# A gated cross-attention block: output projection in 14 tiles from a ring of heads, batch loop unrolled, a pair of scores moved up

## The chip, the cores and the metric

The kernel runs on one core of one Trainium2 chip. The metric is the time of one execution on the device in microseconds (us); shown is the median of three runs. A core has five engines that run their own lists of instructions in the order written and wait for one another by semaphores: TensorE (PE, matmuls; its weight loads are shown as PEld), VectorE (DVE), ScalarE (ACT), GpSimd (POOL) and SyncE (SP, which issues the DMAs here).

## The reference

Eight sequences of 224 tokens of width 512 attend to 750 context rows each, and to themselves; a gated residual follows, and then a feed-forward block whose output goes through five steps of a spiking neuron. All in float32:

```python
def xattn(x, latents):                       # x: context (8, 750, 512), latents: (8, 224, 512)
    xn, ln = layernorm(x, gm, bm), layernorm(latents, gl, bl)
    q = ln @ Wq
    k, v = split(concatenate([xn, ln], axis=-2) @ Wkv, 2)
    # 8 heads of 64
    sim = einsum('bhid,bhjd->bhij', q / scale, k)
    attn = softmax(sim - max(sim))
    return heads_joined(einsum('bhij,bhjd->bhid', attn, v)) @ Wout

x = x + tanh(g_xattn) * xattn(ctx, layernorm(x))
h = square(relu(layernorm(x) @ W_fc.T))
y = h @ W_proj.T
x = x + tanh(g_ffn) * spikes(y) / 5          # five steps: mem = 0.9*mem + y - reset
```

## The kernel before

Every product is made of three matmul passes, because each float32 operand is held as two parts of the type fp32r: ACT writes the high part, DVE the rest. `PASSES` lists the three, so a product over four chunks of 128 has twelve matmuls.

One batch (a sequence) holds 974 keys in eight tiles (six of context, two of 112 latents). For a batch `b` and a pair of heads `p` (four pairs):
- `keys_queries(b, c, us)`: keys and queries of pair `c`, in two banks called `work`.
- `scores(b, p, half)`: scores of the pair, in four banks called `score`; ACT copies them into `probs` (`copy_scores`), DVE folds maxima of the banks (`folds`, tile `top`).
- `maxima`, `max_transposes`, `query_maxima`, `max_rows`, `row_maxima`: the maximum over the keys, by a transpose on PE, a reduction on DVE, a second transpose on PE (the "row transpose") and a spread on DVE, all in the bank `maxes`. `subtract(b, h)` then takes the maximum off (DVE), `exponentials(b, h)` follow on ACT, and POOL sums them (`denominators`).
- `values(b, t)`: value tile `t`, in the banks `work` in turn; ACT copies tiles 0 to 5 out (`copy_values`), and PE waits for the copy of the tile before last. Tile 6 waits for the copy of tile 5.
- `attend`, `totals`: weighted values and denominators, in the bank `heads_out`; DVE divides (`normalise`); `heads_hi` (ACT) and `heads_lo` (DVE) write the two parts of the head pair into `oT`, 224 columns.
- `out_projection(b, i)`: the product of 128 or 96 rows of `oT` with `Wout`, bank `work[i]`; `gated_residual` (DVE) adds it to the residual `xres`, which SP writes to a scratch in DRAM (`residual`).
- `transposes(b + 1, g)`, `hi_chunks`, `lo_chunks`: the normalised inputs of the next batch, transposed and split into `xT`. `variances` and `layer_norm` (ACT), `statistics` (DVE) prepare them.

The order on every engine is written out by hand in `turn` and `batch`. The body of `batch(b)` begins with value tiles 4 and 5 of `b` and ends with scores of pair 1 and value tiles 2 and 3 of `b + 1`; `turn` is its middle, with the projection of batch `b - 1`, the transposes of `b + 1` and the last scores of `b`. The first batch has a `first_turn` without a projection, and the last batch a list of its own, `last_batch`, which also begins the feed-forward block (FFN). In between, `Fori` loops run the body for batches 1 to 6 on each engine (1 to 5 on DVE). The FFN then works on four groups of tokens (512, 512, 256, 512), loaded from the scratch into `zt`; `group_transpose`, `group_hi` and `group_lo` transpose and split them into `zT`, which lies in the room of `xin`, the attention's input tiles; `zt` lies in the room of `offsets`, a small operand of the first batch.

Of the kernel before, what the change touches and what calls it, by code (L numbers as in the profile page):

```python
# [14 lines left out]
P = 128  # L15
# [36 lines left out]
def flamingo_block(nc, x, ctx_in, g_xattn, g_ffn, Wq, Wkv, Wout, gm, bm, gl, bl, WfcT, WprojT, out):  # L52
# [25 lines left out]
    OUT_ROWS = (P, L - P)  # L78
# [12 lines left out]
    assert 4 * P + 2 * CT == T and CT <= P and XS + KEYS + XO <= XW and HALF == 4 * P and D == 512  # L91
    assert 0 < LAST_TG <= TG // 2 and DC == 4 and LAST_TG % P == 0 and GROUPS == 4
# [13 lines left out]
    with keep:  # L106
# [103 lines left out]
        def group_rows(d, g):  # L210

            return d[T0[g] * P:T0[g + 1] * P, :].rearrange("(i r) d -> r i d", r=P)

# [155 lines left out]

        def tile_src(b, t):  # L370
# [29 lines left out]
        def _(sp):  # L400
# [3 lines left out]
            def load_residual(b, i):  # L404
                n = OUT_ROWS[i]
                sp.dma_start(xres[0:n, i, :], x[b, i * P:i * P + n, :]).then_inc(res_in[i], 16)
# [8 lines left out]
            def residual(b, last):  # L415

                for i in range(2):
                    sp.wait_ge(x1_done[i], b + 2)
                    n = OUT_ROWS[i]
                    rows = x1_dram.rearrange("(b r) d -> b r d", b=B)[b, i * P:i * P + n, :]  # L420
                    sp.dma_start(rows, xres[0:n, i, :]).then_inc(x1_out[i], 16)
                    sp.wait_ge(x1_out[i], b * 16 + 16)
                    if not last:
                        load_residual(b + 1, i)
# [27 lines left out]
            for i in range(2):  # L452
                load_residual(0, i)
            refill(0)
            with sp.Fori(1, NA - 1) as b:
                refill(b)
                residual(b - 1, False)

            def load_z(g):
                sp.dma_start(zt[:, 0:NT[g], :], group_rows(x1_dram, g)).then_inc(zt_in, 16)  # L460

            load_z(0)
            residual(NA - 2, False)

# [42 lines left out]
            residual(NA - 1, True)  # L507
# [17 lines left out]
        def _(pe):  # L525
# [24 lines left out]
            def keys_queries(b, c, us=range(3), first=False, after_out=False):  # L550

                cols = slice(c * P, (c + 1) * P)
                for u in us:
# [14 lines left out]
                    elif n < 2 and after_out:  # L568
                        pe.wait_ge(x1_done[n], b)
# [9 lines left out]
            def values(b, t, after_out=False, first=False):  # L579
# [3 lines left out]
                elif t < 6:  # L583
                    if after_out:
                        pe.wait_ge(x1_done[t - 4], b + 1)
# [70 lines left out]
            def out_projection(b, *parts, bank=work, behind=None):  # L656

                for i in parts:
                    if i == 0:
# [1479 lines left out]
```

## Time and profile before

| | |
|---|---|
| median of three runs | 1035.3 us (1035.04 to 1035.96) |
| the profiled execution's own time | 1036.59 us |
| its span, first to last instruction | 1034.8 us |
| PE (matmul) busy | 1020.8 us, 99% |
| DVE busy | 717.4 us, 69% |
| ACT busy | 576.1 us, 56% |
| POOL busy | 310.9 us, 30% |
| mean granted clock of PE | 0.998 of full speed |

The rows further down are from this one profiled execution. In a timeline each row is one instruction, or a few that follow each other in the same form: start and duration in us, engine, line of the kernel before, operation, `out<-in`, shapes, and `x` with their number. In brackets stands the idle time of the engine just before and what ended it. A busy PE is modelled from starts, so distances between starts are safer than durations.

### The profile page before, as it was taken

The page shows a single profiled execution, that of the slowest core. Times are in us where ns is not written, and L with a number is a line of the kernel's source. Part 1 is how long each engine was busy: PE and PEld are TensorE (multiplying, and loading weights), DVE is VectorE, ACT ScalarE, POOL GpSimd, SP SyncE. Part 2 cuts the span into 40 slices and gives each one's busy share as a digit, 9 for nine tenths or more (in the row PEclk, how much of TensorE's full clock was granted, in tenths as well). Part 3 has the DMA queues.
Part 4 walks back from the last instruction along what each step waited for, and adds up shares of the span by engine and source line. Part 5 has one row for each costly group of instructions (what it writes and reads, how often), then busy time and mean ns, then how long its engine had stood idle before and what let it go on. Part 6 is the DMA issues. An engine that isn't in the chain of part 4 may idle for free.

```text
span 1034.8 us, 18568 instructions
## 1 busy us (share of the span) xinstructions
PE 1020.8 (99%) x6887; PEld 836.3 (81%) x6887; DVE 717.4 (69%) x1155; ACT 576.1 (56%) x1117; POOL 310.9 (30%) x289
## 2 busy tenths in 40 slices
PE   6999999999999999999999999999999999999998
PEld 5878778878877887887877787777788888998888
DVE  6599988887997897888799687879434323343342
ACT  5668476567457647656745764466546433455520
POOL 5444543445335344344533534344000000000000
PEclk9999999999999999999999999999999999999999
DMA  6402001200300300120030020132430000200111
GB/s 199 137 1 78 1 1 37 78 1 0 113 0 0 111 2 0 39 73 0 0 113 0 0 76 0 36 93 61 150 122 21 1 1 21 102 1 21 41 61 42
DMA packets 32231, 47.53 MB, mean 46 GB/s; under 512 B 2617, under 2 KB 11849, under 8 KB 32185
## 3 DMA queue, kind: packets, MB, share of 16 engines
q1 hardware_dynamic: 32132, 46.87, 14.6%
q8 instruction: 30, 0.49, 0.2%
q14 instruction: 16, 0.13, 0.0%
q10 hardware_dynamic: 53, 0.04, 0.0%
HBM read 39.56 MB, written 7.34 MB: 45 GB/s over the span
## 4 chain that ended last, share of the span: by engine, by line
PE 95%; DVE 3%; DMA 1%; issue 1%; ACT 0%; SPq 0%; DVEq 0%
PE work L531 40%; PE work L690 14%; PE score L703 14%; PE heads_out L640 10%; PE score L614 9%; PE score L546 2%; PE heads_out L652 1%; PE score L960 1%; PE work L857 1%; DVE top L1502 1%; DMA vals<-in_L_xattn_Wkv 1%; DVE on L1586 1%; DVE probs L1538 1%; PE maxes L627 0%; PE heads_out L531 0%
## 5 line engine op out<-in xcount | busy, mean ns | idle before, releaser
L2017 POOL TENSOR_TENSOR dsum<-dsum,probs 128x448 f32<-128x448 f32 (+1 forms) x186 | 220.5, 1185 | 14.6
L531 PE MATMUL work<-wv,xT 128*128 128x512 f32 (+2 forms) x768 | 185.8, 397 | 0.5 <-DVE kst L1551 0.5
L531 PEld LDWEIGHTS work<-wv,xT 128*128 128x128 f32 (+2 forms) x768 | 137.8, 183 | 37.5 <-issue 2.3
L531 PE MATMUL work<-xT,wk 128*128 128x512 f32 (+3 forms) x708 | 166.8, 387 | 0.0
L690 PE MATMUL work<-zT,wf 128*128 128x512 f32 (+1 forms) x768 | 164.1, 364 | 0.0
L1099 ACT ACTIVATE probs<-score 128x448 f32<-128x448 f32 (+2 forms) x256 | 119.2, 549 | 69.7 <-PE score L614 69.7
L690 PEld LDWEIGHTS work<-zT,wf 128*128 128x128 f32 x768 | 131.5, 189 | 23.0 <-issue 0.7
L531 PEld LDWEIGHTS work<-xT,wk 128*128 128x128 f32 x708 | 129.3, 188 | 24.5 <-DVE qst L1556 0.4
L1538 DVE TENSOR_TENSOR probs<-probs,maxes 128x1792 f32<-128x1792 f32 x64 | 128.4, 2017 | 1.1
L2014 POOL TENSOR_TENSOR dsum<-probs 128x448 f32<-128x448 f32 x31 | 35.7, 1150 | 275.8 <-ACT probs L1105 275.8
L703 PE MATMUL score<-hT,wp 128*128 128x512 f32 (+1 forms) x576 | 117.4, 354 | 0.0
L1677 DVE TENSOR_TENSOR hT<-h,hT 128x512 fp32r<-128x512 f32 (+1 forms) x48 | 29.1, 607 | 123.3 <-ACT hT L1234 123.2
L2022 POOL TENSOR_TENSOR rstd<-ve,halfneg 128x4 f32<-128x4 f32 (+1 forms) x22 | 25.3, 1149 | 283.3 <-ACT ve L1205 201.3
L703 PEld LDWEIGHTS score<-hT,wp 128*128 128x128 f32 x576 | 96.0, 189 | 14.9
L614 PEld LDWEIGHTS score<-qst,kst 64*128 64x128 f32 (+2 forms) x1536 | 87.7, 181 | 21.4 <-issue 21.2
L1104 ACT ACTIVATE probs<-probs 128x1344 f32<-128x1344 f32 x64 | 85.7, 1339 | 32.1 <-DVE probs L1538 32.1
L1222 ACT ACTIVATE relu<-work 128x512 f32<-128x512 f32 (+1 forms) x64 | 34.7, 543 | 122.6 <-PE work L690 122.4
L640 PE MATMUL heads_out<-probs,vals 128*64 128x224 f32 (+1 forms) x992 | 100.8, 355 | 0.0
L614 PE MATMUL score<-qst,kst 64*128 64x224 f32 (+2 forms) x1536 | 99.8, 275 | 0.0
L640 PEld LDWEIGHTS heads_out<-probs,vals 128*64 128x64 f32 (+1 forms) x992 | 68.2, 136 | 27.7 <-issue 5.5
L1502 DVE TENSOR_TENSOR top<-score,top 112x448 f32<-112x448 f32 (+1 forms) x128 | 72.2, 618 | 13.7 <-ACT probs L1099 13.2
L1551 DVE SCALAR_TENSOR_TENSOR kst<-work,shift,kst 128x224 fp32r<-128x224 f32 (+4 forms) x93 | 48.7, 551 | 24.8 <-ACT kst L1131 13.9
(209 smaller groups left out, 1336.4 us busy)
## 6 DMA issues: line engine op xcount, KB each, us to landing
xin<-in_ctx SPq DMA_DIRECT2D x28, 256.0 KB, 4.0
neuron<-in_L_ffn_W_fc SPq DMA_DIRECT2D x16, 256.0 KB, 3.1
neuron<-in_L_ffn_W_proj SPq DMA_DIRECT2D x16, 256.0 KB, 3.2
xin<-in_ctx SPq DMA_DIRECT2D x14, 238.0 KB
xin<-in_x SPq DMA_DIRECT2D x14, 224.0 KB, 6.9
zt<-x_scratch SPq DMA_DIRECT2D x3, 1024.0 KB, 5.4
fin<-x_scratch SPq DMA_DIRECT2D x3, 1024.0 KB, 5.6
out<-fin SPq DMA_DIRECT2D x10, 256.0 KB, 2.1
```

Source lines behind the costliest of these rows:

```text
L531: mm = pe.matmul(bank, lhs(i, k), rhs(j, k), start=(n == 0), stop=(n == len(passes) * chunks - 1))
L614: mm = pe.matmul(score[0:ROWS[t], 2 * (k % 2) + e, t % 2 * L:(t % 2 + 1) * L], kst[rows, s, i, AT[t]:AT[t] + ROWS[t]], qst[rows, s, j, :], ...
L640: mm = pe.matmul(bank[e * DH:(e + 1) * DH, 0:L], vals[0:ROWS[t], t, h * DH:(h + 1) * DH], probs[0:ROWS[t], h % 4, t * L:(t + 1) * L], star ...
L690: mm = pe.matmul(up_bank(j)[:, 0:n], wf[:, w, j, k * P:(k + 1) * P], zT[:, a_, k, 0:n], start=(m == 0 and k == 0), stop=(m == len(PASSES) ...
L703: mm = pe.matmul(score[:, d, 0:n], wp[:, w, j, d * P:(d + 1) * P], h_part(g, j, a_)[:, 0:n], start=(j == 0 and m == 0), stop=(j == FC - 1 ...
L1099: act.activation(probs[0:r, (2 * p + e) % 4, 2 * k * L:(2 * k + 2) * L], score[0:r, 2 * (k % 2) + e, 0:2 * L], ACT.Copy).then_inc(s_copied, 1)
L1104: act.activation(probs[:, h % 4, 0:CTX_TILES * L], probs[:, h % 4, 0:CTX_TILES * L], ACT.Exp)
L1502: dve.tensor_tensor(top[0:r, e, :], score[0:r, 2 * (k % 2) + e, 0:2 * L], other, ALU.max).then_inc(top_done, 1)
L1538: dve.tensor_tensor(v, v, row.to_broadcast([P, TILES, L]), ALU.subtract).then_inc(sub_done, 1)
L1551: ins = dve.scalar_tensor_tensor(kst[:, s, 1, lo:hi], bank[:, lo - at:hi - at], shift[:, 0, c, v:v + 1], kst[:, s, 0, lo:hi].bitcast(F32), ...
L2014: pool.tensor_tensor(total, tile(0), tile(1), ALU.add).then_inc(dchain, 1)
L2017: pool.tensor_tensor(total[0:ROWS[t]], total[0:ROWS[t]], tile(t), ALU.add).then_inc(dchain if t < TILES - 1 else dsum_done, 1)
```

## The change

Batches have 224 rows, and 8 times 224 is 14 times 128. The change lets the output projection work on 14 whole tiles of 128 rows over all batches (`OUT_TILES`), not on two tiles of 128 and 96 rows per batch. For that, the heads of successive batches go into a ring of 384 columns, of which 256 are `oT` and 128 `offsets`; `ring_pieces` cuts a batch's 224 columns where the ring's storage ends. `OUT_AFTER[b]` names the tiles that are complete once batch `b - 1` is: one for `b` = 1 and 5, else two. In turn `b`, `out_projection(b, k)` does the `k`-th of these. The addresses differ from batch to batch, so the loops are unrolled into straight code. `zt` can no longer hold the first FFN tokens, since it shares room with the ring; they go into the first four tiles of `xin` (`z_in`), where `zT` will also be written, so ACT's first copy of them waits for all their transposes. Beside this, the written order moves: scores of pair 1 stand earlier, DVE's subtractions of heads 0 and 1 come after the folds of pair 1, the transposes of pair 1's maxima come earlier, and some copies and variances change places.

```diff
+    OUT_TILES = B * L // P
+    RING = 3 * P
+    OUT_AFTER = [range((b - 1) * L // P if b else 0, b * L // P) for b in range(B + 1)]
...
+        def ring(at):
+            return (oT, at) if at < 2 * P else (offsets, at - 2 * P)
+        def ring_pieces(b):
+            pieces, lo = [], 0
+            while lo < L:
+                at = (b * L + lo) % RING
+                hi = min(L, lo + (2 * P if at < 2 * P else RING) - at)
+                pieces.append((lo, hi, *ring(at)))
+                lo = hi
+            return pieces
...
             refill(0)
-            with sp.Fori(1, NA - 1) as b:
+            for b in range(1, NA - 1):
                 refill(b)
-                residual(b - 1, False)
+                residual(b)
...
+            sp.wait_ge(tr_done, NA * 2 * DC)
             load_z(0)
...
             def turn(b):
                 transposes(b + 1, 0)
-                out_projection(b - 1, 0, behind=(kq_done, b * 12 + 11))
+                out_projection(b, 0, behind=(kq_done, b * 12 + 11))
                 transposes(b + 1, 1)
                 max_transposes(b, 2)
-                out_projection(b - 1, 1, behind=(kq_done, b * 12 + 11))
-                max_rows(b, 2)
-                keys_queries(b + 1, 0, (0,), after_out=True)
+                if len(OUT_AFTER[b]) > 1:
+                    out_projection(b, 1, behind=(kq_done, b * 12 + 11))
+                    max_rows(b, 2)
+                    keys_queries(b + 1, 0, (0,), after_out=True)
+                else:
+                    keys_queries(b + 1, 0, (0,), after_out=True)
+                    max_rows(b, 2)
                 attend(b, 1)
...
             def batch(b, first=False):
                 values(b, 4)
                 values(b, 5)
+                max_transposes(b, 1)
                 keys_queries(b, 2, (2,))
-                max_transposes(b, 1)
+                max_rows(b, 1)
                 values(b, 6)
-                max_rows(b, 1)
                 values(b, 7)
...
             def heads_lo(b, p):
                 dve.wait_ge(ohi_done, b * PAIRS + (p + 1))
-                dve.scalar_tensor_tensor(oT[:, 1, p, 0:L], on32[:, :], shift[:, 2, p, 0:1],
-                                         oT[:, 0, p, 0:L].bitcast(F32), ALU.add, ALU.subtract).then_inc(o_done, 1)
+                for lo, hi, store, at in ring_pieces(b):
+                    ins = dve.scalar_tensor_tensor(store[:, 1, p, at:at + hi - lo], on32[:, lo:hi], shift[:, 2, p, 0:1],
+                                                   store[:, 0, p, at:at + hi - lo].bitcast(F32), ALU.add, ALU.subtract)
+                ins.then_inc(o_done, 1)
...
             def group_hi(g, *tiles):
                 for i in tiles:
-                    act.wait_ge(zt_mm, T0[g] + (i + 1))
+                    act.wait_ge(zt_mm, T0[1] if g == 0 else T0[g] + (i + 1))
```

How the order moves is seen best in the instructions. On PE, at the end of the first batch's body, before: the weighted values of pair 3 (`probs,vals`), value tiles 0 and 1 (`wv,xT`, 24 matmuls), the transpose of the maxima (`rmax`), the totals (`dsum,ones`), then the scores of pair 1 of the next batch (`qst,kst`) in two halves around the row transpose (`qmax`) and value tiles 2 and 3:

```order
L640 MATMUL heads_out<-probs,vals 64x224 x16
L531 MATMUL work<-wv,xT 128x512 x24
L622 MATMUL maxes<-ident,rmax 14x128
L652 MATMUL heads_out<-dsum,ones 64x224 x2
L614 MATMUL score<-qst,kst 128x224 x24
L627 MATMUL maxes<-ident,qmax 128x128
L531 MATMUL work<-wv,xT 128x512 x24
L614 MATMUL score<-qst,kst 119x224 x12
L614 MATMUL score<-qst,kst 112x224 x12
```

And the same place of the change:

```order
L668 MATMUL heads_out<-probs,vals 64x224 x16
L642 MATMUL score<-qst,kst 128x224 x24
L559 MATMUL work<-wv,xT 128x512 x24
L650 MATMUL maxes<-ident,rmax 14x128
L680 MATMUL heads_out<-dsum,ones 64x224 x2
L642 MATMUL score<-qst,kst 119x224 x12
L642 MATMUL score<-qst,kst 112x224 x12
L559 MATMUL work<-wv,xT 128x512 x12
L655 MATMUL maxes<-ident,qmax 128x128
L559 MATMUL work<-wv,xT 128x512 x12
```

The first half of the scores has moved ahead of value tiles 0 and 1, and the second half ahead of tiles 2 and 3.

On DVE, at the end of the second batch's body in the change (the body of the loop before has the row transpose's spread and one subtraction, `probs,maxes`, ahead of the first fold, `score,probs`, and a second one ahead of the other folds, `score,top`):

```order
L1538 TENSOR_TENSOR top<-score,probs 128x448 x2
L1557 TENSOR_REDUCE qmax<-maxes 14x128
L1622 RECIPROCAL on<-heads_out 128x224
L1624 TENSOR_TENSOR on<-heads_out,on 128x224
L1538 TENSOR_TENSOR top<-score,top 119x448 x2
L1538 TENSOR_TENSOR top<-score,top 112x448 x2
L1630 SCALAR_TENSOR_TENSOR oT<-on,shift,oT 128x32
L1630 SCALAR_TENSOR_TENSOR offsets<-on,shift,offsets 128x128
L1630 SCALAR_TENSOR_TENSOR oT<-on,shift,oT 128x64
L1564 STREAM_TRANSPOSE maxes<-maxes 128x448
L1574 TENSOR_TENSOR probs<-probs,maxes 128x1792 x2
```

The subtractions of heads 0 and 1 have moved behind all folds of pair 1 and behind the heads' low part, which stands here in three pieces.

On ACT, from the end of that body into the next turn in the change:

```order
L1198 ACTIVATE vals<-work 128x512
L1138 ACTIVATE probs<-probs 128x1344
L1139 ACTIVATE probs<-probs 112x448
L1198 ACTIVATE vals<-work 128x512
L1174 ACTIVATE nmu<-mv 128x4
L1176 ACTIVATE ve<-mv,eps 128x4
L1174 ACTIVATE nmu<-mv 128x4
L1178 ACTIVATE ve<-mv,eps 128x2
L1182 ACTIVATE ve<-mv,eps 128x2
L1138 ACTIVATE probs<-probs 128x1344
L1139 ACTIVATE probs<-probs 112x448
L1198 ACTIVATE vals<-work 119x512
```

After the copy of value tile 2 come the exponentials of head 0 (two instructions, `probs<-probs`), the copy of tile 3, the variances, the exponentials of head 1 and the copy of tile 4. Behind this row stand two layer norms and the copy of tile 5. Before, the last copies of scores stood between the exponentials of head 0 and the copy of tile 3, and the variances ahead of that copy.

## Rows read from the trace of the kernel before

**Rows 1.** Waits of PE, whole run: in all us, times, longest us.
```profile
PE heads_out L906 <- DMA vectors<-in_L_xattn_bl: 6.5, 1, 6.5
PE work L1016 <- DVE ysmall L1916: 0.3, 1, 0.3
```

**Rows 2.** PE by stretch: stretch, length, busy (matmuls), clock, DMA, GB/s.
```profile
109.00:195.12 86.12, 86.12 (x642) 1.00 0.12 35
195.12:281.25 86.13, 86.13 (x643) 1.00 0.11 34
```

**Rows 3.** Timeline, PE, a turn: start us, us, engine, line, operation, count.
```profile
430.05 3.00 PE L531 MATMUL work<-wo,oT 128*96 128x512 f32 x12
432.91 3.00 PE L531 MATMUL work<-xT,wk 128*128 128x512 f32 x12
443.64 1.51 PE L614 MATMUL score<-qst,kst 64*119 64x224 f32 x24
```

**Rows 4.** Timeline, DVE, the same turn.
```profile
431.31 3.02 DVE L1637 SCALAR_TENSOR_TENSOR xT<-score,gain,xT 128x238 fp32r<-128x238 f32 x8
434.24 0.74 DVE L1647 SCALAR_TENSOR_TENSOR xres<-work,gate,xres 96x512 f32<-96x512 f32 x1
434.90 0.44 DVE L1593 SCALAR_TENSOR_TENSOR oT<-on,shift,oT 128x224 fp32r<-128x224 f32 x1
442.37 1.15 DVE L1502 TENSOR_TENSOR top<-score,probs 128x448 f32<-128x448 f32 x2
```

**Rows 5.** Timeline, PE, end of one batch and start of the next.
```profile
474.19 0.27 PE L622 MATMUL maxes<-ident,rmax 128*14 128x128 f32 x1
482.18 1.52 PE L614 MATMUL score<-qst,kst 64*119 64x224 f32 x24
483.63 5.84 PE L531 MATMUL work<-wv,xT 128*119 128x512 f32 x24
490.67 3.04 PE L531 MATMUL work<-wv,xT 128*112 128x512 f32 x12
```

**Rows 6.** Timeline, DVE, the same stretch.
```profile
475.29 0.68 DVE L1521 TENSOR_REDUCE qmax<-maxes 14x128 f32<-14x512 f32 x1
476.00 1.56 DVE L1586 RECIPROCAL on<-heads_out 128x224 f32<-128x224 f32 x1
478.59 2.02 DVE L1538 TENSOR_TENSOR probs<-probs,maxes 128x1792 f32<-128x1792 f32 x1
484.22 2.22 DVE L1502 TENSOR_TENSOR top<-score,top 119x448 f32<-119x448 f32 x4 [0.25 <-ACT probs L1099]
```

**Rows 7.** Timeline, ACT, the same stretch.
```profile
484.82 0.23 ACT L1140 ACTIVATE nmu<-mv 128x4 f32<-128x4 f32 x1
485.57 0.61 ACT L1164 ACTIVATE vals<-work 128x512 f32<-128x512 f32 x1
486.05 1.35 ACT L1104 ACTIVATE probs<-probs 128x1344 f32<-128x1344 f32 x1
488.21 1.55 ACT L1156 ACTIVATE xin<-xin,nmr,rstd 128x512 f32<-128x512 f32 x2
489.62 0.62 ACT L1164 ACTIVATE vals<-work 119x512 f32<-119x512 f32 x1
```

**Rows 8.** Timeline, PE and DVE, first batch.
```profile
62.29 1.50 PE L531 MATMUL work<-xT,wq 128*128 128x226 f32 x12
61.34 2.46 DVE L1603 BATCH_NORM_STATS2 bn<-xin 128x6 f32<-128x512 f32 x4
64.31 0.68 DVE L1521 TENSOR_REDUCE qmax<-maxes 14x128 f32<-14x512 f32 x1
```

**Rows 9.** Timeline, POOL, end of the same batch as rows 5.
```profile
464.47 7.59 POOL L2017 TENSOR_TENSOR dsum<-dsum,probs 128x448 f32<-128x448 f32 x6
```

**Rows 10.** Timeline, PE and DVE, last batch, transposes of the FFN's first tokens.
```profile
687.77 1.91 PE L673 MATMUL score<-ident,zt 128*128 128x128 f32 x16
690.70 2.48 DVE L1662 TENSOR_TENSOR zT<-score,zT 128x512 fp32r<-128x512 f32 x4
```

More of the change, by code:

```diff
@@ L77, in flamingo_block @@
     AT = [sum(ROWS[:t]) for t in range(TILES)]
-    OUT_ROWS = (P, L - P)
+    OUT_TILES = B * L // P
+    RING = 3 * P
+    OUT_AFTER = [range((b - 1) * L // P if b else 0, b * L // P) for b in range(B + 1)]
+    OUT_SLOT = {i: i - tiles[0] for tiles in OUT_AFTER for i in tiles}
+    SLOT_TILES = [[i for i in range(OUT_TILES) if OUT_SLOT[i] == s] for s in range(2)]
+    OUT_COUNT = {i: SLOT_TILES[OUT_SLOT[i]].index(i) + 1 for i in range(OUT_TILES)}
     XW = 1024
@@ L91, in flamingo_block @@
     assert 4 * P + 2 * CT == T and CT <= P and XS + KEYS + XO <= XW and HALF == 4 * P and D == 512
+    assert all(len(tiles) <= 2 for tiles in OUT_AFTER) and OUT_TILES * P == B * L
     assert 0 < LAST_TG <= TG // 2 and DC == 4 and LAST_TG % P == 0 and GROUPS == 4
@@ L413, in refill, with residual @@
                         load_tile(b + 1, t)
[L415 to L424, printed above, removed]
+            def residual(b):
+                for i in OUT_AFTER[b]:
+                    s, n = OUT_SLOT[i], OUT_COUNT[i]
+                    sp.wait_ge(x1_done[s], n + 1)
+                    sp.dma_start(x1_dram[i * P:(i + 1) * P, :], xres[:, s, :]).then_inc(x1_out[s], 16)
+                    sp.wait_ge(x1_out[s], n * 16)
+                    if n < len(SLOT_TILES[s]):
+                        load_residual(SLOT_TILES[s][n])
             def load_weight(i, w, at):
@@ L505, in _ @@
                 load_piece(n)
-            residual(NA - 1, True)
+            residual(NA)
             load_fin(0)
@@ L672, in group_transpose @@
                 for k in range(DC):
-                    mm = pe.transpose(bank[:, k * P:(k + 1) * P], zt[:, i, k * P:(k + 1) * P], ident[:, :])
+                    mm = pe.transpose(bank[:, k * P:(k + 1) * P], z_in(g)[:, i, k * P:(k + 1) * P], ident[:, :])
                 mm.then_inc(zt_mm, 1)
@@ L765, in batch @@
                 attend(b, 3)
+                scores(b + 1, 1, 0)
                 values(b + 1, 0)
@@ L769, in batch @@
                 totals(b, 3)
-                scores(b + 1, 1, 0)
+                scores(b + 1, 1, 1)
+                values(b + 1, 2)
                 max_rows(b + 1, 0)
-                values(b + 1, 2)
                 values(b + 1, 3)
-                scores(b + 1, 1, 1)
             def last_batch(b):
-                out_projection(b - 1, 0, 1, behind=(v_done, b * VF + 3))
+                out_projection(b, 0, 1, behind=(v_done, b * VF + 3))
                 values(b, 4, after_out=True)
@@ L937, in _ @@
             batch(0, first=True)
-            with pe.Fori(1, NA - 1) as b:
+            for b in range(1, NA - 1):
                 batch(b)
@@ L1439, in _ @@
             batch(0, first=True)
-            with act.Fori(1, NA - 1) as b:
+            for b in range(1, NA - 1):
                 batch(b)
@@ L1804, in batch @@
                     statistics(b + 2, 0)
-                folds(b + 1, 0, 2)
+                folds(b + 1, 0, 2, 3)
                 kq_lo_parts(b + 1, 2, 0)
@@ L1878, in _ @@
             batch(0, first=True)
-            with dve.Fori(1, NA - 2) as b:
+            for b in range(1, NA - 2):
                 batch(b)
@@ L2099, in _ @@
             batch(0, False, first=True)
-            with pool.Fori(1, NA - 1) as b:
+            for b in range(1, NA - 1):
                 batch(b, False)
```

106 lines of the change are left out of this document (58 added, 48 removed).

## The prediction

> **What bounds the kernel now.** I read the waits of PE first, then PE's busy time batch by batch, then the timelines of PE, DVE and ACT over one turn and over the seam between two batches. The waits view of PE has seven entries; the first and the last of them [rows 1] frame it. The longest is 6.5 us at the very start, and the rest are small. The windows say the same: one batch is 86.12 to 86.13 us long and PE is busy for all of it at the full granted clock, 2.4 GHz [rows 2]. So the time is the length of PE's list. Work taken from PE counts in full, unless PE then runs into an engine that it used to stay behind; and an order in which PE arrives earlier than the data costs, however idle the other engines are on average.
>
> **What the change removes.** Sixteen projections of 128 or 96 rows become fourteen of 128. The second projection of a turn starts at 430.05 and the keys' product behind it at 432.91 [rows 3], so one is worth 2.86 us of PE, and two 5.7 us. The two that vanish are the second ones of turns 1 and 5, where only one whole tile is finished. A tile of 128 rows instead of 96 has the same twelve matmuls of 512 columns, so I put that at nothing: PE streams columns, and the row counts change only the weights.
>
> **What takes part of it back: DVE's chain in those two turns.** From the split of the transposed inputs to the first fold of pair 3, DVE runs without a gap worth naming. That fold ends at 442.37 + 1.15 = 443.52, and PE needs it halfway through the scores that start at 443.64 and last 1.5, so at about 444.4 [rows 3, 4]. With a hand-over that is 0.8 us of slack. DVE itself loses the second gated residual, 434.90 - 434.24 = 0.66 us [rows 4]. PE becomes 2.86 us shorter in front of that point, so it may gain only 0.8 + 0.66 less what the split heads add (next paragraph: 0.26 in turn 1, 0.13 in turn 5): 1.20 and 1.33, together 2.5 us instead of 5.7. Before that point the keys' product would also meet the first gated residual about half a microsecond early; that wait lies inside the same loss. Bounds: 5.7 if DVE has hidden slack, 1.5 if it has none.
>
> **The ring's pieces.** The heads of a batch now lie across the borders of the ring. Batches 0 and 7 stay one piece, 2 to 5 become two, 1 and 6 three, for each of four head pairs, on ACT and on DVE. Eight instructions of 238 and 224 columns start 2.93/8 = 0.37 us apart on DVE; 512 columns against 224 cost 0.74 against 0.44, which is 1.04 ns a column [rows 4]. So the fixed part of one is 0.37 - 0.24 = 0.13 us, and that is my price for each piece more (0.05 to 0.2). ACT's pieces lie in front of waits for PE and cost nothing.
>
> **The moved scores: a new chain across the seam.** This is the term that decides. PE now runs the first half of pair 1's scores ahead of the values, so the order behind the transpose of the maxima (at 474.19) is: totals, second half of the scores, two value tiles with the row transpose between, two more value tiles, transpose, queries, row transpose, and then value tile 6. Its length is unchanged pieces of the old order: 482.18 - 474.19 = 7.99 and 490.67 - 483.63 = 7.04, together 15.03 us [rows 5]. Value tile 6 writes the bank that ACT empties with its copy of value tile 5, and ACT does that copy behind the exponentials of heads 0 and 1. These hang on DVE's subtraction of head 0, which now stands behind the folds of pair 1. So the chain from the same transpose is:
> - DVE: the transpose itself 0.27 [rows 5], query maxima 0.71, normalise with the row transpose 2.59, four folds 2.2, the heads' low part 0.4 [rows 4, 6], the subtraction 2.02 [rows 6]: 8.2 us.
> - ACT: exponential of head 0, 1.68 (2.16 for exponential and copy, less a copy's 0.48), copy of tile 3 0.48, the variances 0.75, exponential of head 1 with the copy of tile 4 2.16, two layer norms 1.41, the copy of tile 5 0.62 [rows 7]: 7.1 us.
>
> That makes 15.3 against 15.03, so PE waits 0.26 us at value tile 6. Hand-overs, and DVE reaching its query maxima at about the moment of the transpose, add 0.1 to 0.2; I take 0.4 a batch (0 to 0.7). Before, the copy of tile 5 stood at 489.62, ended at 490.24 and PE came at 490.67 [rows 5, 7]: no wait. On top come two sets of pieces, of pairs 2 and 3, which lie in this chain: 0.26 where the heads have two pieces, 0.52 where three. Turn 1 then costs 0.4, turn 2 0.92, turns 3 to 6 0.66 each: 4.0 us. The last batch has no statistics in front and has the projection there, and I give it nothing.
>
> **The first batch.** The row transpose of pair 1 is moved ahead of value tile 6. In the first batch DVE does the statistics of the next batch from 61.34 on, ahead of that pair's query maxima, which end at 64.31 + 0.68 = 64.99; the queries that now stand directly ahead of the row transpose start at 62.29 and leave PE free at about 63.6 [rows 8]. PE waits 1.4 us there. Later in this batch it waits for DVE anyway, and what is behind on ACT is behind by less, so I take 1.1 (0.5 to 1.4).
>
> **Edits that I put at nothing.** The copies of the moved scores must wait on ACT until POOL has summed the pair before, at 464.47 + 7.59 = 472.06 [rows 9]; the folds that need them come after DVE's statistics, some 3 us later, and without that cover the wait would reach PE's second half of the scores. The FFN's first tokens share room with their own transposes, so ACT's first copy waits for all sixteen transposes, until 687.77 + 1.91 = 689.68; DVE takes the first copy up at 690.70, and a copy of 512 columns takes about 0.6 [rows 7, 10], so it is covered; uncovered it would cost PE under 1 us once. SP's loads keep their place in the turn, and their data is wanted a batch later.
>
> **The unrolled loop.** A stretch that ends in the first pass of the loop takes 86.12 us, and the next, which crosses the branch back, 86.13 [rows 2]; so the five returns cost 0.01 us each and unrolling gives back 0.05 us. The Trainium skill, "Runtime: NRT & Kernel Launch", section "Instruction fetch mechanics", says that a taken branch whose target is not among the instructions held breaks the sequential prefetch and stalls, and that full unrolling is preferred for it. By that rule this edit would give back five stalls; by the trace there are none to be had, and the sum goes by the trace.
>
> **Sum.** -2.5 + 4.0 + 1.1 = +2.6 us. The profiled execution took 1036.59 us (span 1034.8), so it would take 1039.2; the median of the runs shown is 1.3 us lower, and on it I predict 1037.9 us.
>
> **Rivals.**
> - *The seam holds.* If DVE reaches the subtraction half a microsecond sooner than I add up, or the pieces cost 0.05, value tile 6 hardly waits, and the first batch gives its wait back. For it: the margin is 0.26 us in 15, less than 2%. Against it: each summand is a distance between starts in the trace. Then -2.5 to -1.5: about 1033.0 us.
> - *The other side: both projections come through whole.* It needs more than 2 us of slack in DVE's turn beyond the 0.8 that I read, and a quiet seam: 1035.3 - 5.7 = 1029.6 us. Against it: DVE's rows follow each other without a gap in that turn [rows 4].
> - *More late than I see.* The same chain, with handovers twice as dear, and the later subtraction of head 1 delaying POOL's sums until the totals wait too. From 0.8 us a batch on this decides: +5 to +7, about 1041.3 us.
> - *Unrolling pays.* Were a branch back dearer than the windows show, ten times the 0.01 us of [rows 2] for each of five returns, the time would be 0.5 us less than forecast, 1037.4 us. Against it: PE is busy through the stretch that holds the branch.
>
> **How the numbers follow.** My forecast (+0.5 to +4.5 us) has 0.50, the quiet seam 0.20, the full gain 0.10, the longer chain 0.18, a dear branch 0.02. A measurement of this kernel tells about 0.2%, 2.1 us, from no change. Of the forecast's 0.50 some 0.30 lies above that, of the longer chain nearly all (0.17): slower 0.47. Faster: the full gain, half of the quiet seam and a little of the rest, 0.21. Same: 0.32. The range of 1032.0 to 1041.0 leaves out the full gain and the far end of the longer chain. The forecast's own range is 1035.8 to 1039.8.
>
> **What would show it.** In the profile after: two fewer groups of twelve matmuls from the output weights; in turns 1 and 5 a PE wait for DVE's fold or its gated residual; in each turn a short PE wait for ACT's copy of value tile 5; in the first batch one of about 1.4 us for the query maxima. The prediction is wrong if PE's waits stay at the few small ones of before, or if the batches' lengths change for another reason, such as slower matmuls.

## The result: slower, and by three times the forecast

The changed kernel takes 1044.19 us (1043.5 to 1044.84), the kernel before 1035.46 us in the same rounds (1035.04 to 1035.96): a ratio of 1.0082 (95% interval 1.0069 to 1.0094), 8.7 us slower. I had forecast +2.6. Its profiled execution took 1043.50 us, with a span of 1041.7.

PE's waits in the kernel after, in all us, times, longest us (before, the seven entries were small but for the first, [rows 1]):

```profile
...
PE work L559 <- ACT vals L1198: 4.4, 11, 1.0
PE score L642 <- DVE top L1538: 2.3, 5, 0.8
PE maxes L655 <- DVE qmax L1557: 1.2, 1, 1.2
PE work L559 <- DVE xres L1688: 0.9, 2, 0.5
...
```

All four are new; left out are the old wait at the start and seven entries of 0.3 to 0.9 us in all. The first has the wait that the prediction named, at value tile 6 for ACT's copy of tile 5: 0.18 us in each of the six seams. The other five of its eleven, up to 1.0 us, come one tile earlier, at value tile 5 for the copy of tile 3. The second and the last hold those of the one-tile turns, and the third is the first batch's.

To place the loss I cut both runs at the starts of PE's attends, which stand in the same order in both. From the first attend of a batch to the third is the turn; from the last attend of a batch to the first of the next is the seam. Two such stretches of the kernel before (stretch, length, PE busy with its matmuls, granted clock, DMA share, GB/s):

```profile
152.01:195.05 43.04, 43.04 (x337) 1.00 0.24 69
207.06:238.14 31.08, 31.08 (x198) 1.00 0.00 1
```

The kernel after: turns 1 and 5, then the seams 0 to 1, 1 to 2, 2 to 3, 3 to 4, 4 to 5 and 5 to 6:

```profile
153.06:195.03 41.97, 40.72 (x325) 1.00 0.19 61
503.54:545.38 41.84, 40.76 (x325) 1.00 0.20 61
121.45:153.06 31.61, 31.35 (x198) 1.00 0.00 1
207.04:240.33 33.29, 31.79 (x199) 1.00 0.00 1
295.46:328.50 33.04, 31.77 (x198) 1.00 0.00 1
383.60:415.45 31.85, 31.36 (x199) 1.00 0.00 1
470.50:503.54 33.04, 31.74 (x198) 1.00 0.00 1
557.39:589.37 31.98, 31.47 (x199) 1.00 0.00 1
```

The turns have the twelve matmuls less and are 1.07 and 1.20 us shorter, where 1.20 and 1.33 were forecast. The seams are 0.5, 2.2, 2.0, 0.8, 2.0 and 0.9 us longer; with 0.2 for the last one this makes 8.5 where I had 4.0. The first batch costs 1.5 more. The clock is full throughout, a seam has its 198 or 199 matmuls as before, and the other turns differ by under 0.1 us: -2.3 + 8.5 + 1.5 = +7.7. (The end lies 6.9 later in the trace, because this execution started up about 1 us sooner: the first row transpose starts at 48.41 us, before at 49.40. The 1.0 us that the medians differ by beyond 7.7 is not placed.)

From the seam 1 to 2 on, the instructions are the same but for the way in which the heads are cut; the seam 0 to 1, whose heads are one piece, costs 0.5. In the dear ones, 2 to 3 and 4 to 5, the pieces have 192 and 32, or 128 and 96 columns, in this order (in 1 to 2 there are three); in the cheap ones, 3 to 4 and 5 to 6, 96 and 128, or 32 and 192. DVE's timeline in the seam 2 to 3:

```profile
298.75 0.87 DVE L1630 SCALAR_TENSOR_TENSOR oT<-on,shift,oT 128x192 fp32r<-128x192 f32 x1
299.55 1.13 DVE L1630 SCALAR_TENSOR_TENSOR offsets<-on,shift,offsets 128x32 fp32r<-128x32 f32 x1
300.60 0.81 DVE L1587 SCALAR_TENSOR_TENSOR kst<-work,shift,kst 128x238 fp32r<-128x238 f32 x2
301.33 1.01 DVE L1546 TENSOR_TENSOR top<-top 128x448 f32<-128x448 f32 x1
312.36 0.41 DVE L1630 SCALAR_TENSOR_TENSOR oT<-on,shift,oT 128x192 fp32r<-128x192 f32 x1
312.68 0.24 DVE L1630 SCALAR_TENSOR_TENSOR offsets<-on,shift,offsets 128x32 fp32r<-128x32 f32 x1
```

The same two pieces take 0.87 and 1.13 us for pair 2, and 0.41 and 0.24 for pair 3, fourteen microseconds later. The piece of 32 columns takes longer than the one of 192. POOL's sums of pair 3 in the meantime, one instruction a line:

```profile
298.26 1.15 POOL L2057 TENSOR_TENSOR dsum<-dsum,probs 119x448 f32<-119x448 f32 x1
299.48 1.15 POOL L2057 TENSOR_TENSOR dsum<-dsum,probs 112x448 f32<-112x448 f32 x1
300.71 1.15 POOL L2057 TENSOR_TENSOR dsum<-dsum,probs 112x448 f32<-112x448 f32 x1
```

They end at 299.41, 300.63 and 301.86. The DVE pieces end at 299.62 and 300.68, the first step of the maxima at 301.33 + 1.01 = 302.34: each shortly after a POOL instruction. The two keys' splits from 300.60 on, which read a bank that PE wrote, overlap POOL as well and take no longer than usual. In the cheap seam 3 to 4, DVE and POOL again:

```profile
386.89 0.76 DVE L1630 SCALAR_TENSOR_TENSOR offsets<-on,shift,offsets 128x96 fp32r<-128x96 f32 x1
387.57 0.34 DVE L1630 SCALAR_TENSOR_TENSOR oT<-on,shift,oT 128x128 fp32r<-128x128 f32 x1
387.61 1.31 POOL L2057 TENSOR_TENSOR dsum<-dsum,probs 112x448 f32<-112x448 f32 x1
```

Here the first piece is short, so the second starts 0.04 us ahead of POOL's next instruction and takes its usual 0.34, and POOL takes 1.31 instead of 1.15. In the dear seam POOL started at 299.48 and the piece at 299.55: 0.07 us late, and it stood for 0.9 us. Behind it in the dear seam, DVE is late at the query maxima, 1.9 us after PE's transpose (305.76), and PE pays at the second half of the moved scores and at value tile 5:

```profile
307.62 0.68 DVE L1557 TENSOR_REDUCE qmax<-maxes 14x128 f32<-14x512 f32 x1
307.64 0.88 PE L642 MATMUL score<-qst,kst 64*112 64x224 f32 x12 [0.26 <-DVE top L1538]
317.92 2.35 PE L559 MATMUL work<-wv,xT 128*119 128x512 f32 x9 [0.83 <-ACT vals L1198]
```

So the theory to test (A): a DVE instruction that reads both its tensors from SBUF stands while a POOL instruction runs that started ahead of it, so a piece costs up to the length of one instead of 0.13 us; the new order has no slack behind the pieces. The rivals: the moved order alone costs it (B); pieces cost the same wherever they stand (C); the longer code costs fetch time (D); the chain is too long whatever POOL does (E).

The trace of before had the evidence. Three groups of DVE by operation, durations as shortest, median and longest in ns:

```profile
L1593 DVE SCALAR_TENSOR_TENSOR oT<-on,shift,oT x32: 440/452/1152, 79.2 to 725.0; 128x224 fp32r<-128x224 f32 x32
L1502 DVE TENSOR_TENSOR top<-score,top x128: 611/615/627, 38.7 to 702.4; 119x448 f32<-119x448 f32 x64, 112x448 f32<-112x448 f32 x64
L1510 DVE TENSOR_TENSOR top<-top x32: 616/626/1499, 41.4 to 703.0; 128x448 f32<-128x448 f32 x32
```

The folds (second line) have one input in the score banks and last 611 to 627 ns every time. The first step of the maxima has the same shape with both inputs in SBUF and lasts up to 1499, and the heads' low part up to 1152; in the seams from 1 to 2 up to 5 to 6 the one piece of pair 2 already took 0.55 to 0.56 us. I had read only the single 0.44 of [rows 4], which stands in the turn with POOL idle.

### The profile page after: what moved, and what is told of

It is laid out like the page before. It is cut to its first block, busy times and chain, and to the rows that moved or that the text cites. A ratio compares the mean times of both kernels' runs of the same rounds, so it can differ in the third digit from the quotient of the medians.

```text
span 1041.7 us, 17392 instructions
## 1 busy us (share of the span) xinstructions
PE 1019.6 (98%) x6863; PEld 834.1 (80%) x6863; DVE 724.2 (70%) x1185; ACT 580.1 (56%) x1149; POOL 307.0 (29%) x289
## 4 chain that ended last, share of the span: by engine, by line
PE 73%; DVE 18%; ACT 5%; issue 4%; DMA 0%; POOL 0%; DVEq 0%; ACTq 0%; POOLq 0%
PE work L559 25%; PE work L720 14%; PE score L733 13%; PE heads_out L668 7%; PE score L642 6%; DVE top L1538 4%; DVE probs L1574 2%; DVE on L1622 2%; DVE bn L1641 2%; DVE xT L1675 2%; DVE kst L1587 1%; PE score L574 1%; PE score L994 1%; DVE top L1546 1%; ACT probs L1133 1%
## 5 line engine op out<-in xcount | busy, mean ns | idle before, releaser
L2062 POOL TENSOR_TENSOR rstd<-ve,halfneg 128x4 f32<-128x4 f32 (+1 forms) x22 | 22.7, 1031 | 297.8 <-ACT ve L1242 201.3
```

## The experiments

Each ratio is against the kernel before, timed beside it on the same chip, at 1035.9 to 1036.2 us. A difference to the changed kernel is one of medians taken beside another baseline (1035.5), so it carries up to 0.7 us from that alone; the stretches of the traces do not.

**1. The old order with the ring.** PE, ACT and DVE go back to the old order at seam and batch start; ring and projections stay. A part of it:

```
                 attend(b, 3)
-                scores(b + 1, 1, 0)
                 values(b + 1, 0)
                 values(b + 1, 1)
                 max_transposes(b + 1, 0)
                 totals(b, 3)
+                scores(b + 1, 1, 0)
...
+                heads_lo(b, 1)
                 query_maxima(b, 3)
-                heads_lo(b, 1)
```

> The fourteen projections, the ring with its pieces, the unrolled loop and the FFN's loads of the changed kernel, but PE, ACT and DVE walk the seam and the batch's start in the order of the kernel before. Theory A (the excess is the heads' pieces on DVE stretched while POOL sums, and it hurts because the new order has no slack behind them): the projections give 2.3 us, the first batch's wait of 1.2 us is gone, and the pieces are partly covered by the 0.43 us of slack that the copy of value tile 5 had before; 1033 to 1035.5 us. Rival B (the moved order alone costs all of the excess, pieces are cheap): 1032.5 to 1033.5. Rival C (the pieces or the longer code cost the same wherever they stand): 1037 to 1039.

Measured: 1038.73 us, ratio 1.0027 (1.0017 to 1.0036). That is the number of rival C, and above A's. The waits have moved to another place:

```profile
PE maxes L655 <- DVE qmax L1558: 4.1, 7, 0.9
```

In this order the query maxima of pair 3 stand behind the pieces of pair 1, and those of the next pair 0 behind the pieces of pair 2, both times with POOL at work. In batch 2 DVE's 32 columns of `offsets` take 1.15 us at 279.62, ahead of the query maxima at 280.80. Batch 0, whose heads are one piece, and batches 3 and 5, whose first piece is the short one (96 and 128 columns, 32 and 192), have no such wait. So A's mechanism held and its statement that the old order covers the pieces did not.

**2. The new order without pieces.** The kernel before, its projections and single heads, walking the changed kernel's order (the reverse of the edit of experiment 1).

> The kernel before with its sixteen projections, one piece of heads and its loops, but with the changed kernel's order on PE, ACT and DVE at the seam and at the batch's start. Theory A: 0.4 to 0.8 us for each of seven seams and 1.2 to 1.5 for the first batch, 1039 to 1042 us. Rival B: the seams cost as much without pieces, 8.5 + 1.5, about 1045. Rival C: the order is worth what I had summed or less, 1036.5 to 1039.

Measured: 1041.07 us, ratio 1.0049 (1.0035 to 1.0063), in A's range (1039 to 1042) and above that of the run's rival C. The seam 2 to 3:

```profile
294.88:326.48 31.60, 31.42 (x199) 1.00 0.00 0
```

This and the five other seams are 0.5 to 0.6 us longer than before, and the first batch waits 1.2. Rival B falls: without pieces no seam costs 2 us.

**3. The new order with one piece.**

```
-                pieces.append((lo, hi, *ring(at)))
...
+            return [(0, L, oT, b % 2 * (2 * P - L))]
...
-            return max(0, ((b + 1) * L - 1 - RING) // P + 1)
+            return b * L // P
```

The last line makes ACT wait for every projection of older heads before it writes over them.

> The changed kernel with one edit: a batch's heads are written in one piece, always into the first 256 columns of the ring, so the projections from the other places read old data and the output is not the reference's; every instruction but the heads' pieces stays. Theory A: the three dear seams (1 to 2, 2 to 3, 4 to 5) fall from about 2 us to about 0.5 and the others a little; 1038 to 1040 us. Rival B (order) and rival D (fetch of the longer code): 1042 to 1044, since at 0.13 us a piece only some 2 us can come back.

Measured: 1039.51 us, ratio 1.0031 (1.0022 to 1.004), 4.7 us under the changed kernel. The seam 2 to 3:

```profile
294.11:325.80 31.69, 31.47 (x199) 1.00 0.00 1
```

All six are now alike, 0.6 us over before, together 3.6; the pieces were 8.5 - 3.6 = 4.9 us.

**4. Unrolled loops alone**, on all five engines; PE's:

```
-            with pe.Fori(1, NA - 1) as b:
+            for b in range(1, NA - 1):
```

> The kernel before with its five loops unrolled and nothing else. Theory A, and the prediction: no change, within 0.5 us of before. Rival D (longer code costs fetch time): 1 to 4 us slower. The rival of the prediction, a dear branch: 0.5 us faster.

Measured: 1036.15 us, ratio 1.0000 (0.9991 to 1.0009). Rival D falls. The interval alone leaves 0.9 us either way; the trace settles the rival of a dear branch: from the first attend to those of the last batch it is 0.2 us shorter than before, 0.03 a batch, where a dear branch would have given 0.5. The Trainium skill, "Runtime: NRT & Kernel Launch", section "Instruction fetch mechanics", ties the stall of a taken branch to a target that is not among the instructions held, and says that kernels prefer full unrolling for it. No run here shows what was held; unrolling had no effect in this kernel.

**5. The same pieces, behind the statistics.**

```
                 kq_lo_parts(b + 1, 2, 0)
-                heads_lo(b, 2)
                 kq_lo_parts(b + 1, 2, 1)
                 maxima(b + 1, 0)
                 if ahead:
                     statistics(b + 2, 1)
+                heads_lo(b, 2)
                 folds(b + 1, 1, 1)
```

> The changed kernel with one line moved: on DVE the low parts of pair 2's heads, still in their pieces, stand behind the second statistics of the seam, when POOL has ended its sums of pair 3, instead of two instructions ahead of the maxima, while POOL still sums. Theory A (a piece is dear only while POOL sums): the pieces go back to 0.25 to 0.45 us each, the seams 1 to 2, 2 to 3 and 4 to 5 fall from about 2 us to 0.6 to 0.9; 1039.5 to 1041 us. Rival E (the pieces have a cost of their own, or the chain is too long whatever POOL does): 1043 to 1045 us, as the chain up to the subtraction holds the same instructions.

Measured: 1038.59 us, ratio 1.0026 (1.0015 to 1.0038): 5.6 us come back, by the medians, from one moved line. DVE in the seam 2 to 3; POOL's last sum there ends at 295.45 + 5.30 = 300.75:

```profile
297.90 0.61 DVE L1546 TENSOR_TENSOR top<-top 128x448 f32<-128x448 f32 x1
302.63 0.39 DVE L1630 SCALAR_TENSOR_TENSOR oT<-on,shift,oT 128x192 fp32r<-128x192 f32 x1
302.94 0.24 DVE L1630 SCALAR_TENSOR_TENSOR offsets<-on,shift,offsets 128x32 fp32r<-128x32 f32 x1
```

0.87 and 1.13 have become 0.39 and 0.24. The seams now cost 0.1 to 0.4 us, but for 1 to 2. It and the seam 2 to 3 by length:

```profile
206.15:238.70 32.55, 31.47 (x198) 1.00 0.00 1
293.88:325.38 31.50, 31.32 (x199) 1.00 0.00 1
```

In the seam 1 to 2 the first step of the maxima, now earlier, met a POOL sum in place of the pieces and took 1.54 us instead of 0.61. In the other seams up to 5 to 6 it came within 0.03 us of the start of a sum and went first, and POOL stood; at 297.90 both start together:

```profile
210.26 1.54 DVE L1546 TENSOR_TENSOR top<-top 128x448 f32<-128x448 f32 x1
297.90 1.61 POOL L2057 TENSOR_TENSOR dsum<-dsum,probs 112x448 f32<-112x448 f32 x1
```

So part of this gain, 0.9 us more than A's range allowed, hangs on a tie that the one seam lost.

Rivals C and E fall: the chain to the subtraction holds the same instructions in both kernels.

**6. POOL's sums of pair 3 made short.**

```
+                w = 8 if p == 3 else L
-                total = dsum[:, at:at + 2, :]
-                tile = lambda t: probs[0:ROWS[t], at:at + 2, t * L:(t + 1) * L]
+                total = dsum[:, at:at + 2, 0:w]
+                tile = lambda t: probs[0:ROWS[t], at:at + 2, t * L:t * L + w]
```

> The changed kernel, in which POOL's seven instructions for the sums of pair 3 work on 8 of 224 columns, so the denominators of this pair are not the reference's; nothing else is changed. Theory A: without POOL's long instructions DVE's pieces of pair 2 and the first step of the maxima take their undisturbed times; 1038.5 to 1040.5 us. Rival E: POOL was never waited for by PE, so nothing changes, 1043 to 1045 us.

Measured: 1037.60 us, ratio 1.0015 (1.0006 to 1.0024), 6.6 us under the changed kernel, one microsecond better than A said. The pieces stand where the change put them. The seams 1 to 2 (three pieces) and 2 to 3 (two):

```profile
206.92:238.42 31.50, 31.32 (x198) 1.00 0.00 1
293.53:325.03 31.50, 31.32 (x199) 1.00 0.00 1
```

The piece of 32 columns in the second of them, and the query maxima, 0.3 us after PE's transpose (303.82) instead of 1.9:

```profile
297.14 0.24 DVE L1630 SCALAR_TENSOR_TENSOR offsets<-on,shift,offsets 128x32 fp32r<-128x32 f32 x1
304.13 0.68 DVE L1557 TENSOR_REDUCE qmax<-maxes 14x128 f32<-14x512 f32 x1 [0.24 <-PE maxes L650]
```

With POOL out of the way the seams cost 0.25 us with one piece, 0.30 to 0.42 with two and 0.42 with three, and the last one 0.2: 2.4 in all. Of the 8.5 us, some 6.1 were therefore DVE standing behind POOL, and 2.4 the order with its pieces undisturbed. (Short sums also end a wait of ACT for POOL; experiment 5, which leaves POOL as it is, has the same seams within 0.12 us but for 1 to 2.)

**7. The old order, mended.** As experiment 1, but with the query maxima of pair 3 ahead of the pieces of pair 1, and on DVE:

```
-                heads_lo(b, 2)
                 kq_lo_parts(b + 1, 2, 1)
                 folds(b + 1, 0, 3)
                 maxima(b + 1, 0)
                 if ahead:
                     statistics(b + 2, 1)
+                heads_lo(b, 2)
                 query_maxima(b + 1, 0)
```

> Fourteen projections and the ring in the order of the kernel before, with two differences on DVE: query maxima of pair 3 ahead of the low parts of pair 1, as in the changed kernel, and the low parts of pair 2 behind the second statistics, when POOL is idle. Theory A: of the run with the old order the waits of 0.6 to 0.9 us for the query maxima go in batches 1, 2, 4, 5 and 6 (3 us) and those of 0.85 to 0.95 at three seams (2.6 us); 1033 to 1034.5 us. Rival: the pieces cost about 0.9 us wherever they are put, and 1036 to 1038 remain.

Measured: 1036.63 us, ratio 1.0002 (0.9993 to 1.0011), a number in the rival's range. The trace does not bear the rival out: the waits in the middle of the batch are gone and the seams from 2 to 3 up to 5 to 6 cost 0.15 each. A's number was 2 us too low even so. What it had missed is the seam 1 to 2, which still costs 1.45, for a reason that the next trace shows.

**8. Folds ahead in the one-tile turns**, on top of experiment 7.

```
-                normalise(b, 1)
-                folds(b, 3, 1)
+                if len(OUT_AFTER[b]) > 1:
+                    normalise(b, 1)
+                    folds(b, 3, 1)
+                else:
+                    folds(b, 3, 1)
+                    normalise(b, 1)
```

> As the run before it (the old order, mended), and in turns 1 and 5, which have one projection, DVE's first folds of pair 3 stand ahead of the normalisation of pair 1 (1.9 us) instead of behind it. If these folds are what PE waits for there (0.8 us a turn), 1031.5 to 1033 us; if the later normalisation makes the heads of pair 1 late for somebody, or the keys' split behind is the next wait, no better than the run before it.

Measured: 1034.99 us, ratio 0.9989 (0.998 to 0.9998), better than experiment 7 but not the 1031.5 to 1033 of a full gain. The turns 1 and 5 are 0.35 us shorter each by the traces, less than that wait (0.73 and 0.63 us in experiment 7), since the split of the keys' second half is the next wait there. Both traces put the gain at 0.7 us, the medians at 1.6, with intervals that overlap. The seam 1 to 2, DVE and POOL:

```profile
211.31 1.60 DVE L1547 TENSOR_TENSOR top<-top 128x448 f32<-128x448 f32 x1
211.28 1.16 POOL L2063 TENSOR_TENSOR dsum<-dsum,probs 112x448 f32<-112x448 f32 x1
```

POOL's last sum started 0.03 us before the maxima; it ended at 212.44, and the maxima at 212.91, 0.47 later. The three pieces, behind POOL's end, take 0.68 us together, from 217.04 to 217.72.

**9. Pieces behind the query maxima**, on top of experiment 8.

```
-                heads_lo(b, 2)
                 query_maxima(b + 1, 0)
+                heads_lo(b, 2)
```

> The run with the first folds ahead (old order, mended), and DVE's low parts of pair 2 one place further on, behind the query maxima of pair 0 of the next batch. In that run the seam 1 to 2 still cost 1.4 us and four others 0.17 us each, for these query maxima stood behind three or two pieces. Theory A: 0.85 us come back at the seam 1 to 2 (three pieces) and most of 4 x 0.17; 1033.3 to 1034.2 us. Rival: the chain to the subtraction is what counts and the pieces stay in it, so the wait only moves on; 1034.5 to 1035.5.

Measured: 1033.66 us, ratio 0.9978 (0.9969 to 0.9987): 2.2 us faster than the kernel before and 10.5 under the changed one, with the ring and its fourteen projections. The seams 1 to 2 and 2 to 3:

```profile
203.91:236.10 32.19, 31.43 (x198) 1.00 0.01 1
291.23:322.31 31.08, 31.08 (x198) 1.00 0.00 1
```

The second is as short as before. The first keeps 1.1 us, and 0.76 of it is PE's wait for the query maxima behind the same stretched step; this is not mended. The number fell in A's range, though the seam 1 to 2 gave back 0.33 us and not 0.85. Against experiment 8 the intervals overlap; the seams of the traces show 1.0 us.

**10. Score copies ahead of the exponential**, on ACT in turns 1 and 5, on top of experiment 9.

```
-                exponentials(b, 4)
-                copy_scores(b, 3, 0, 1)
+                if len(OUT_AFTER[b]) > 1:
+                    exponentials(b, 4)
+                    copy_scores(b, 3, 0, 1)
+                else:
+                    copy_scores(b, 3, 0, 1)
+                    exponentials(b, 4)
```

> As the run before it, and on ACT, in turns 1 and 5, the first score copies of pair 3 ahead of the exponential of head 4. DVE's folds waited 1.0 us for these copies there. If the copies are the end of that chain, up to 0.5 us a turn, 1032.5 to 1033.5; if the later exponentials of heads 4 and 5 delay POOL's sums and then PE, no gain or a loss of up to 1 us.

Measured: 1035.44 us, ratio 0.9995 (0.9986 to 1.0004), against 0.9978: 1.8 us slower by the medians, 1.5 in the two turns by the traces. DVE waited 0.1 us for these copies instead of 1.0, but ACT's second exponential, and its split of the keys behind it, came later, and PE waited there:

```profile
PE work L559 <- DVE kst L1592: 2.5, 6, 0.6
```

The same entry has 1.3 us in 4 times in experiment 9. It is a loss, larger than the 1 us I allowed, and by another engine's wait than I had named.

**11. The first batch's row transpose put back** in the changed kernel.

```
-                max_rows(b, 1)
+                if not first:
+                    max_rows(b, 1)
                 values(b, 6)
+                if first:
+                    max_rows(b, 1)
```

> The changed kernel, in whose first batch alone PE's row transpose of pair 1 stands behind value tile 6 again. The wait of 1.2 us there is the prediction's term of 1.1 for the first batch. If it counts, 1.0 to 1.3 us less than the changed kernel, about 1043.0; if later waits for DVE in that batch took it up anyway, no difference, 1044.2.

Measured: 1041.99 us, ratio 1.0061 (1.0047 to 1.0075) against 1.0082: 2.2 us less by the medians, whose intervals overlap. I had put about 1043.0. By the traces the stretch from the scores ahead of it (46.88 us, here 46.69) to the third attend of the first batch is 1.56 us shorter, and the stretch from the same place to the end 1.24. The row transpose after, and in this run:

```profile
64.05 0.33 PE L655 MATMUL maxes<-ident,qmax 128*128 128x128 f32 x1 [1.16 <-DVE qmax L1557]
```

```profile
65.33 0.27 PE L655 MATMUL maxes<-ident,qmax 128*128 128x128 f32 x1
```

**12. Pieces alone in the kernel before.** Its order, loops and projections; the heads of each batch in three pieces at the same place, on ACT and on DVE. DVE's part:

```
+                for lo, hi in ((0, 32), (32, 160), (160, L)):
+                    ins = dve.scalar_tensor_tensor(oT[:, 1, p, lo:hi], on32[:, lo:hi], shift[:, 2, p, 0:1],
+                                                   oT[:, 0, p, lo:hi].bitcast(F32), ALU.add, ALU.subtract)
```

> The kernel before with its order, projections and loops; only the heads of every batch are written by three instructions (32, 128 and 64 columns, to the same place) instead of one, on ACT and on DVE. Theory A (a piece that meets POOL's sums takes up to 1 us): 0.9 us at each of six or seven seams and 0.9 in the middle of each batch, as in batch 1 of the run with the old order, 1045 to 1049 us. Rival, the prediction's price of 0.13 us a piece, hidden behind PE: 1036 to 1037.5.

Measured: 1049.71 us, ratio 1.0134 (1.0119 to 1.015): the largest loss of all, 13.8 us and 0.7 above A's range, from writing the same columns in three instructions. ACT's pieces are not what costs in the seams: DVE is idle ahead of its own pieces at three places only, one in the first batch and two in the last.

```profile
PE maxes L627 <- DVE qmax L1523: 8.1, 13, 0.9
```

The seam 1 to 2, and the stretch from second to third attend of batch 2, by length:

```profile
211.12:243.11 31.99, 31.19 (x198) 1.00 0.00 1
268.55:286.76 18.21, 17.81 (x148) 1.00 0.43 131
```

The seams cost 0.9 us each but for the last, and the stretch between those attends, 17.60 us before, costs 0.6 in each batch. The three pieces of pair 2 take 1.70 us together at 301.09 in this trace, with POOL at work, and 0.68 behind POOL's end in experiment 8. The rest of the loss lies in the first batch (2.8 us) and, as one wait of 1.3 us, at the last projection.

## Why the prediction was right in direction and wrong in size

- **What bounds the kernel** held: PE's list, at full clock, with each new wait added in full.
- **The two projections:** -2.5 forecast, -2.3 measured, by both waits that were named. PE met the first gated residual half a microsecond early, and in the scores of pair 3 it waited for the fold that stands behind DVE's normalisation (the last two rows):

```profile
173.38 2.97 PE L559 MATMUL work<-xT,wk 128*128 128x512 f32 x12 [0.47 <-DVE xres L1688]
185.85 0.88 PE L642 MATMUL score<-qst,kst 64*112 64x224 f32 x12 [0.78 <-DVE top L1538]
182.76 1.55 DVE L1622 RECIPROCAL on<-heads_out 128x224 f32<-128x224 f32 x1
184.65 1.15 DVE L1538 TENSOR_TENSOR top<-score,probs 128x448 f32<-128x448 f32 x2
```

- **The moved scores:** the chain over ACT's copies was the right one, and PE waits at value tile 6 as forecast. 0.4 us a seam was forecast (0 to 0.7); with POOL out of the way and the heads in one piece, as in the seam 0 to 1, it is 0.14 (experiment 5) and 0.25 (experiment 6).
- **The ring's pieces: the step that failed.** "So the fixed part of one is 0.37 - 0.24 = 0.13 us, and that is my price for each piece more (0.05 to 0.2)." I took this price from splits that read a bank of scores, and the 0.44 us of a whole head from a place where POOL is idle. Pieces of pair 2 are made while POOL sums pair 3. A stretched piece cost 0.46 (0.87 against 0.41) to 0.89 us (1.13 against 0.24) there, 4.9 us for all where the sum had 1.6 (experiment 3). With it fell "DVE reaching its query maxima at about the moment of the transpose": in the seam 2 to 3 DVE came 1.9 us after it, and 0.3 with POOL out of the way. Another 2 us or so, an estimate from 0.6 us a seam in experiment 3 against 0.25 in the one-piece seam of experiment 6, is the same stretch on the single head and on the first step of the maxima, which stood under POOL in the old order too, but with slack behind them.
- **Where POOL is idle, the price was right.** In experiment 6 PE starts value tile 6 25.58, 25.71 and 25.84 us after the seam's first matmul with one, two and three pieces: 0.13 us for each more. These are the pieces of pair 3. Those of pair 2, which the sum charged as well, then vanish in DVE's wait for the transpose, so the forecast's 4.0 us for the seams was too high for undisturbed pieces (2.4) and too low for the real ones (8.5).
- **The first batch:** 1.1 forecast (0.5 to 1.4), 1.5 in the trace, and 1.2 to 1.6 by experiment 11; the wait was 1.16 where 1.4 was named, and it was not won back later in that batch.
- **Unrolling:** nothing, as forecast (experiment 4). **The edits put at nothing** stayed so: ACT's copies of the moved scores waited 3.33 us for POOL at 301.94 and were in time for the folds at 306.47, the last batch's attends keep their distances to 0.05 us, and from the last of them to the end, the FFN with its first copies included, the two traces differ by 0.1.
- **The rivals:** that more is late than I see (1041.3 us) came nearest, but its mechanism, dearer handovers and late totals, is not what happened. The range ended at 1041.0, since its upper end was made of the same undisturbed durations. The sum -2.3 + 2.4 + 6.1 + 1.5 is 7.7 of the 7.9 us by which the two traces differ behind the start-up. Without the 6.1 it is +1.6, so the direction did not hang on the step that failed.

## What to carry to other kernels

Before splitting or moving an instruction, look at its group's longest duration beside its median, and at what the other engines do at the place it goes to: the group with 440/452/1152 ns had a hidden neighbour, and the stall counts as busy time, so that no view of waits shows it. On DVE, put instructions with both inputs in SBUF where POOL is idle, and leave those with an input in PSUM beside POOL's long ones; that, with the old order of the seam and one pair of folds moved, turned this change from 0.8% slower to 0.2% faster. Count pieces by what a single instruction may wait for, not by its columns.

## What the runs showed of the hardware

A DVE instruction whose two tensors are both in SBUF does not share time with a POOL instruction on SBUF that came first: it ends shortly after POOL's does, 0.05 us with 32 columns (300.68 after 300.63), 0.21 with 192 (299.62 after 299.41) and 0.47 with 448 (212.91 after 212.44). That is about 1 ns a column, as undisturbed (0.24 us with 32, 0.41 with 192), so its columns pass only once POOL is done. Those with a PSUM input kept 611 to 627 ns in 128 cases, in 99 of which POOL was at work for more than half of the time. The Trainium skill, "SBUF — State Buffer", section "Who interferes with whom", says this: a DVE instruction with two SBUF inputs contends with a GpSimd instruction that reads SBUF, one with at most one such input does not (outside the 2-port modes), the shared ports are an exclusive lock, and the order of issue decides who blocks. The traces agree on both sides: a piece that came 0.07 us after POOL took 1.13 us instead of 0.24, and a POOL sum that came 0.04 us after a piece took 1.31 instead of 1.15. Where the recorded starts lie within 0.03 us they do not tell who wins: the maxima at 211.31 in experiment 8 stood behind a sum that started 0.03 us sooner, and those at 124.91 in experiment 5, also 0.03 us behind, took 0.61 us while POOL's sum took 1.66. So each piece is one more occasion to come second: 224 columns in one piece took 0.71 us under POOL in experiment 2, three pieces 1.70 in experiment 12; and a short first piece, which lets the next one start in the 0.08 us between two POOL instructions, is cheaper than a long one.
